# Two-layer graph network: 16 degree-row gathers issued in the first part, and scatter waits per tile in the last two octets

**Profile.** The page is one execution under the profiler, slowest core; times in us unless marked ns, Lnnn a source line. Parts: engine busy times, 40 slices in busy tenths (PEclk is TensorE's granted clock), DMA queues, the critical chain, the costliest instruction groups (busy, mean ns, idle before and its releaser), DMA issues.

```text
span 1789.5 us, 27428 instructions
## 1 busy us (share of the span) xinstructions
PE 1373.3 (77%) x8615; PEld 1056.0 (59%) x8615; DVE 1242.0 (69%) x2998; ACT 821.1 (46%) x1906; POOL 1251.0 (70%) x1211
## 2 busy tenths in 40 slices
PE   3799885567556688888877678967887887779993
PEld 1466553335434467767666556746777776657772
DVE  6999873138678866666667567856675676688883
ACT  0233324465455444444333233424565565566662
POOL 5888777477777777777077777547777567776733
PEclk9899997678788799999888889979898899899997
DMA  1232233687677467777576557854453544233431
GB/s 47 52 69 56 69 71 71 193 240 218 183 203 213 122 150 178 180 177 167 135 202 175 163 164 195 221 146 112 135 144 101 129 136 116 64 109 130 138 110 47
DMA packets 446072, 247.49 MB, mean 138 GB/s; under 512 B 363261, under 2 KB 391228, under 8 KB 445780
## 3 DMA queue, kind: packets, MB, share of 16 engines
q1 hardware_dynamic: 408168, 214.47, 43.6%
q0 software_dynamic: 37760, 31.26, 7.6%
HBM read 155.46 MB, written 91.69 MB: 138 GB/s over the span
## 4 chain that ended last, share of the span: by engine, by line
PE 37%; POOL 18%; issue 11%; ACT 7%; DVE 7%; DMA 1%; POOLq 0%; ACTq 0%; DVEq 0%; SPq 0%
POOL p_cio L2385 11%; POOL p_xs L2394 6%; PE bank_e L1391 5%; PE bank_fl L1380 4%; PE bank_e L1266 4%; PE bank_e L1243 3%; PE bank_d L1266 3%; PE bank_d L1281 2%; PE bank_d L1292 2%; PE bank_e L1527 2%; PE bank_e L1483 2%; PE bank_d L1254 2%; PE bank_e L1444 1%; PE bank_e L1416 1%; PE bank_e L1429 1%
## 5 line engine op out<-in xcount | busy, mean ns | idle before, releaser
L2394 POOL DMA_INDIRECT p_xs<-table_x,p_code_x x196 | 205.4, 1048 | 109.8 <-issue 57.6
L522 POOL DMA_INDIRECT p_own<-in_x_dram,p_dst_u x198 | 237.1, 1198 | 64.3 <-issue 60.0
L2456 POOL DMA_INDIRECT out_dram<-p_res,out_u x198 | 204.2, 1031 | 110.1 <-issue 62.8
L2394 POOL DMA_INDIRECT p_xs<-table_h,p_code_c x196 | 204.2, 1042 | 99.1 <-issue 59.4
L2385 POOL DMA_INDIRECT p_cio<-table_c,row_u x196 | 197.4, 1007 | 80.6 <-issue 59.4
L2394 POOL DMA_INDIRECT p_xs<-in_x_dram,src_u x196 | 197.7, 1009 | 59.7 <-issue 59.7
L620 PE MATMUL bank<-p_hot_hi,p_hot_lo 128*128 128x392 f16 x784 | 150.7, 341 | 21.0 <-DVE p_hot_hi L965 20.5
L620 PEld LDWEIGHTS bank<-p_hot_hi,p_hot_lo 128*128 128x128 f16 x784 | 76.0, 100 | 89.1 <-DVE p_hot_hi L965 35.0
L1266 PE MATMUL bank_d<-gW,p_h1T 128*128 128x128 f32 x784 | 112.9, 291 | 2.7 <-DVE p_h L2068 2.6
L1266 PEld LDWEIGHTS bank_d<-gW,p_h1T 128*128 128x128 f32 x784 | 106.7, 207 | 4.8 <-issue 4.0
L1292 PE MATMUL bank_d<-p_hsT,gW 128*128 128x512 f32 x196 | 103.9, 612 | 4.0 <-ACT p_hsT L1607 4.0
(11 more groups left out here) (379 smaller groups left out, 3680.6 us busy)
## 6 DMA issues: line engine op xcount, KB each, us to landing
p_seg<-seg_d SPq DMA_DIRECT2D x72, 512.0 KB, 5.3
p_xin<-in_x_dram SPq DMA_DIRECT2D x97, 256.0 KB, 3.1
out_dram<-p_ot SPq DMA_DIRECT2D x97, 256.0 KB
p_res<-in_edge_attr_dram SPq DMA_DIRECT2D x24, 512.0 KB
p_res<-dst_rows SPq DMA_DIRECT2D x24, 512.0 KB, 6.4
seg_d<-p_seg SPq DMA_DIRECT2D x24, 512.0 KB, 7.0
table_h<-p_res SPq DMA_DIRECT2D x48, 256.0 KB, 3.8
table_x<-p_res SPq DMA_DIRECT2D x48, 256.0 KB, 3.9
```

The costliest lines, as they stand in the source:

```text
L522: pool.indirect_dma_start(own[:, o % VO, t * D:(t + 1) * D], None, x, bass.IndirectOffsetOnAxis(ap=dst_u[:, n:n + 1], axis=0), bounds_chec ...
L2394: pool.indirect_dma_start(xs[:, g % VG, t * D:(t + 1) * D], None, table, bass.IndirectOffsetOnAxis(ap=rows[:, n:n + 1], axis=0), bounds_ch ...
L2456: pool.indirect_dma_start(out, bass.IndirectOffsetOnAxis(ap=out_u[:, n:n + 1], axis=0), res[:, n, :], None, bounds_check=last_node, oob_is ...
```

**Timings so far.**

| what | value |
|---|---|
| median of 3 runs | 1792.34 us |
| the profiled execution's own time | 1791.1 us |
| its span in the trace | 1789.5 us |
| TensorE busy | 1373.3 us, 77% |
| VectorE busy | 1242.0 us, 69% |
| GpSimd busy | 1251.0 us, 70% |
| ScalarE busy | 821.1 us, 46% |
| chain that ended last, by engine | PE 37%, POOL 18%, issue 11%, ACT 7%, DVE 7% |
| mean granted TensorE clock | 0.892 of full speed |

**Reference program.**

```python
h = relu(layernorm(x))
mask = (src != dst)
inv_out = rsqrt(segment_sum(mask, src) + 1)[:, None]     # degrees
inv_in  = rsqrt(segment_sum(mask, dst) + 1)[:, None]
for W, b in ((W1, b1), (W2, b2)):                        # layer 0
    hs  = h * inv_out
    agg = segment_sum(hs[src] * mask, dst) + hs
    h   = leaky_relu((agg * inv_in) @ W + b)
x = x + h
h = relu(layernorm(x))                                   # layer 1
w = ssp(ssp(radial @ W1 + b1) @ W2 + b2)
s = segment_sum(h[src] * w * edge_h, dst)
out = x + ssp(ssp(s / max(count(dst), 1) @ W3 + b3) @ W4 + b4)
```

**Change tried.** The degree rows of octets 0 and 1 (16 tiles) are gathered by GpSimd at the end of the first part, after its own 198 gathers and after the store of `table_c` has landed; `cio` and their semaphore live across both parts, and the second part's loop starts at octet 2. The store of `table_c` is issued two octets earlier. `chunks_due` holds a number for each tile: octets 0 to 22 still wait once, for their last tile, and each tile of octets 23 and 24 waits for its own chunk. SyncE confirms a chunk one tick after its store instead of two, and does so before the next chunk's store and not behind the next load.

```diff
@@ -130,8 +130,10 @@
         rc_slot = sb("rc_slot", [P, T2])
         root_rows = sb("root_rows", [P, 2, P])
         out_scale2 = sb("out_scale2", [P, NC])
-        chunks_due = sb("chunks_due", [1, NO], I32)
+        chunks_due = sb("chunks_due", [1, T2], I32)
         unsorted = sb("unsorted", [1, 1], I32)
+        cio = sb("cio", [P, T, CROW])
+        s_ci_first = ctx.enter_context(nc.semaphore("s_ci_first"))
 
 
         signals = []
@@ -290,6 +292,7 @@
         W_LOADS = 19
         IO_GROUPS = -(-NBLK // 8)
         DUE = 10
+        EARLY = 2
         signals = []
         with ExitStack() as ph:
             def sb(name, shape, dt=F32):
@@ -346,7 +349,7 @@
             lo_f = sb("lo_f", [P, 2, T])
             hi_f = sb("hi_f", [P, 2, T])
             row_f = sb("row_f", [P, 2, T])
-            due_f = sb("due_f", [1, NO], I32)
+            due_f = sb("due_f", [1, T - 1], I32)
             dst_last = sb("dst_last", [P, T + 1])
             prev_col = sb("prev_col", [P, 2])
             carr = sb("carr", [P, 2, P])
@@ -461,7 +464,7 @@
                             store_own(o)
                         if o == 5:
                             store_biases()
-                        if o == OWN_IN_HIST + 5:
+                        if o == OWN_IN_HIST + 3:
                             sp.wait_ge(s_cols, 1)
                             sp.dma_start(table_c.rearrange("(p r) k -> p (r k)", p=P),
                                          both[:].rearrange("p r k -> p (r k)")).then_inc(s_tst, 16)
@@ -523,6 +526,13 @@
                                 own[:, o % VO, t * D:(t + 1) * D], None, x,
                                 bass.IndirectOffsetOnAxis(ap=dst_u[:, n:n + 1], axis=0),
                                 bounds_check=last_node, oob_is_err=False).then_inc(s_own[o % VO], 16)
+                    last_c = pool.to_reg(P * NC - 1)
+                    pool.wait_ge(s_tst, 16)
+                    for n in range(EARLY * J):
+                        pool.indirect_dma_start(
+                            cio[:, n, :], None, table_c,
+                            bass.IndirectOffsetOnAxis(ap=row_u[:, n:n + 1], axis=0),
+                            bounds_check=last_c, oob_is_err=False).then_inc(s_ci_first, 16)
 
                 @block.tensor
                 def _(pe):
@@ -852,11 +862,10 @@
 
                     def step_due():
 
-                        link(dve.tensor_copy(due_f[:, 0:NO - 1],
-                                             dst_last[0:1, 1:(NO - 1) * J + 1].rearrange("o (n j) -> o n j", j=J)[:, :, J - 1]))
-                        link(dve.tensor_scalar(due_f[:, 0:NO - 1], due_f[:, 0:NO - 1], 10, None, ALU.logical_shift_right))
-                        dve.memset(chunks_due[:, NO - 1:NO], NBLK)
-                        dve.tensor_scalar(chunks_due[:, 0:NO - 1], due_f[:, 0:NO - 1], 1, NBLK, ALU.add, ALU.min)
+                        link(dve.tensor_copy(due_f[:], dst_last[0:1, 1:T]))
+                        link(dve.tensor_scalar(due_f[:], due_f[:], 10, None, ALU.logical_shift_right))
+                        dve.memset(chunks_due[:, T - 1:T2], NBLK)
+                        dve.tensor_scalar(chunks_due[:, 0:T - 1], due_f[:], 1, NBLK, ALU.add, ALU.min)
 
                     def step_total():
 
@@ -1038,7 +1047,7 @@
         HIST_LAST = NO + 2
         VS, VG, VX, VOUT = 3, 5, 8, 3
         LEAD = VX - 5
-        CONFIRM = 2
+        CONFIRM = 1
         A_LAST, C_LAST, D_LAST = NO + 2, NO + 1, NO + 3
         points = ([("B", k, i) for k in range(HIST_LAST) for i in range(2)] + [("AC", 0, 0)]
                   + [("C", k, i) for k in range(NO - 2) for i in range(4)] + [("CD", 0, 0)]
@@ -1100,7 +1109,6 @@
             assert taken[0] <= T2 * D - 13 * W
 
             seg = sb("seg", [P, VS, J, P])
-            cio = sb("cio", [P, T, CROW])
             spare = cio[:].rearrange("p t k -> p (t k)")
             fl_odd = spare[:, 0:T]
             ends2 = spare[0:D, T:3 * T].rearrange("p (k t) -> p k t", t=T)
@@ -1149,7 +1157,7 @@
             ot = sb("ot", [P, VOUT, W])
 
             s_init, s_zrow, s_perm = sem("s2_init"), sem("s2_zrow"), sem("s2_perm")
-            s_ci = [sem(f"s2_ci{j}") for j in range(5)]
+            s_ci = [s_ci_first] + [sem(f"s2_ci{j}") for j in range(1, 5)]
             s_er = [sem(f"s2_er{u}") for u in range(2)]
             s_eh = [sem(f"s2_eh{u}") for u in range(2)]
             s_rows = [sem(f"s2_rows{u}") for u in range(2)]
@@ -1838,12 +1846,12 @@
                         for m in parts[point]:
                             c = m // 3
                             if m % 3 == 0:
+                                if 0 <= c - 5 - CONFIRM < NBLK:
+                                    confirm(c - 5 - CONFIRM)
                                 if 0 <= c - 5 < NBLK:
                                     store_out(c - 5)
                                 if c + LEAD < NBLK:
                                     fetch_x(c + LEAD)
-                                if 0 <= c - 5 - CONFIRM < NBLK:
-                                    confirm(c - 5 - CONFIRM)
 
                     def edges(to, v, signal, o):
                         if o == NO - 1:
@@ -2006,8 +2014,9 @@
                         dense(("D", k, 3))
                     dense(("E", 0, 0))
                     for c in range(TICKS - 5, NBLK):
+                        confirm(c - CONFIRM)
                         store_out(c)
-                    for c in range(TICKS - 5 - CONFIRM, NBLK):
+                    for c in range(NBLK - CONFIRM, NBLK):
                         confirm(c)
                     sp.wait_ge(s_sc, 16 * T2)
 
@@ -2379,7 +2388,7 @@
                     last_x = pool.to_reg(SL2 + SLOTS - 1)
 
                     pool.wait_ge(s_init, 1)
-                    for o in range(NO):
+                    for o in range(EARLY, NO):
                         for t in range(nt(o)):
                             n = o * J + t
                             pool.indirect_dma_start(
@@ -2449,10 +2458,12 @@
 
                     for o in range(NO):
                         pool.wait_ge(S["res"], o + 1)
-                        pool.wait_ge(s_stored, pool.value_load(chunks_due[:, o:o + 1], min_val=1, max_val=NBLK))
-                        pool.sem_inc(s_turn, 1)
                         for t in range(nt2(o)):
                             n = o * J + t
+                            if o >= NO - 2 or t == 0:
+                                due = n if o >= NO - 2 else n + J - 1
+                                pool.wait_ge(s_stored, pool.value_load(chunks_due[:, due:due + 1], min_val=1, max_val=NBLK))
+                                pool.sem_inc(s_turn, 1)
                             pool.indirect_dma_start(
                                 out, bass.IndirectOffsetOnAxis(ap=out_u[:, n:n + 1], axis=0),
                                 res[:, n, :], None,
```

**Estimate beforehand.** GpSimd's queue of gathers was taken to set when stage A begins, and scatters behind the last dense store to set the end: 1792.3 - 18 (early gathers) - 7.5 (scatter waits) = about 1767 us, range 1758 to 1781.

**After the run.** Faster: a run takes 1.3% less time than it did.

The kernel after took 1768.53 us, the median of 4 runs (1766.95 to 1772.33), against 1793.64 us before (4 runs, 1788.96 to 1795.77). The ratio is 0.9867, with a 95% interval of 0.9841 to 0.9893, so 25.1 us were won between the medians, 19.2 to 28.5 by the interval. The profiled executions took 1769.03 us after and 1791.1 us before, 22.1 us apart, and their spans 1767.4 and 1789.5 us.

What follows compares the result with a forecast made beforehand.

Steps and rivals of the forecast that it cites:

- GpSimd's queue of gathers sets when stage A begins: Second part: GpSimd issues one gather each 1.30 us without a break; moving 16 into its idle 21.20 us gains 18 us.
- what the barrier gives back: End of first part: early gathers end at about 335, barrier about 2 us later, GpSimd ahead by about 19 us.
- VectorE's room to follow: Second part before stage A: VectorE's 27.6 us of waits leave room; the late gather covers up to 5.7 us unrecovered.
- The end: Last two octets' scatters: only four tiles need the last chunk, ending near 1774.5 instead of 1782.2, 7.7 us less.
- The fear that did not come true: Slower, chance 0.02: first gain lost, SyncE's confirmations ahead of loads expose 2.02 us at ten ticks, about 1807 us.

**Why the prediction was right.**

It forecast 1767 us and 25.5 us of gain; 1768.53 us and 25.1 us were measured between medians. The mechanism was right in both halves, and so was the size of each as far as the runs tell: the early gathers alone won 18.7 us between medians (11.5 to 21.9 by the interval) where 18 were forecast, and the new scatter waits and confirmations alone 6.7 us (1.1 to 9.0) where 7.5 were. That the sum came within half a microsecond is partly luck, since the interval of the gain is 19.2 to 28.5 us.

**The main cause of the gain: GpSimd's queue of gathers sets when stage A begins.** The prediction said that from the start of the second part on GpSimd issues gathers without a break, so that gathers taken out of that stretch bring stage A forward. That holds. With 16 of them moved into the idle end of the first part, the first gather of x starts 16.3 us earlier (592.35 to 576.03), stage A 15.5 us earlier and the last dense store 14.4 us earlier. Moving only 8 put the gathers of x 6.3 us and the median 6.6 us behind the kernel with 16, although its second part started 4.0 us sooner; moving 24 started the second part 11.7 us later than with 16 and left the time at 1770.19 against 1768.53 us. Were it the start of the second part that counts, the kernel with 8 would have been some 4 us faster than with 16 and that with 24 some 12 us slower. The earlier store of the table was not tried alone; the moved gathers account for the lead without it, as the next paragraph counts.

**The term that varies: what the barrier gives back.** The prediction took 2 us for the later start of the second part, so a lead of some 19 us for GpSimd, of which it counted 18. Between the profiled executions before and after, the start came 4.0 us later, 338.33 against 334.33 us, and the lead was 16.3 us. But another pair of traces reads otherwise. With only the scatter waits and confirmations changed, the gathers stand as in the kernel before, and the second part started at 336.47; with only the early gathers it started at 337.73, 1.3 us later. There the gathers of x came 19.2 us earlier (595.57 to 576.37) and stage A 19.3 us earlier (634.74 to 615.48). In both pairs the lead is the 20.8 us of moved gathers less the later start, to half a microsecond: 16.8 against 16.3 and 19.5 against 19.2. The forecast's 2 us lie between the two, so the runs do not show this term to be wrong; they show that it differs by some 3 us from one pair of traces to the other.

What the step left out is the time between the last gather and the next part. It had the gather's end about right (335; its row ends at 334.05) and put the next part some 1.2 us behind it, at 334.33 + 2. It started 4.3 us behind. Part of that is plain in the two rows of DMA activity of the kernel after, from 333 to 339 us in 40 slices of 0.15 us (busy tenths and GB/s):

```profile
DMA  0002000000021000000000000000000000000000
GB/s 0 0 1 7 1 1 0 0 0 0 0 5 5 1 1 0 0 0 0 0 0 0 0 0 0 0 0 0 0 0 0 0 0 0 0 0 0 0 0 0
```

The last early gather's packets run to about 335.2, 1.2 us after its row has ended. The Trainium skill, in Perfetto Trace Analysis, "DMA Instruction — SWDGE (GPSIMD)", says that such a row ends when the descriptors are written and not when the data has moved; this trace agrees, with those 1.2 us. The other 3.1 us, up to 338.33, no run here explains. A late last gather is not needed for it: with 8 early gathers, whose last row had ended 10.2 us before, the next part still started 6.3 us after SyncE had issued the first part's last store, where the kernel before took 3.3 us.

**VectorE's room to follow.** The prediction counted on its 27.6 us of waits for degree rows. They fell to 14.3 us, and with 24 early gathers to 3.3. So the room was there: 16.3 us of lead made 15.5 us at stage A, and 19.2 made 19.3 in the other pair. On the chain of the kernel after, the step into stage A is the landing of the fourth batch of degree rows and VectorE's work on it, and before it was a late gather of x. Which of the two it is does not hang on the change alone: with only the scatter waits and confirmations changed, the chain also passes through the fourth batch, and with 24 early gathers through a gather of x. Both come out of GpSimd's queue.

From stage A's first sum to the last dense store it is 1136.5 us before and 1137.6 after, which is why 15.5 us became 14.4. With each half alone it is 1138.0 and 1135.2 us, so 1.1 us lies within what executions differ by, and the gain was carried through the stages behind as forecast.

**The end.** The prediction estimated that only four scatters would need the last chunk, where fourteen had been held for it and ten had followed its landing, and reckoned 7.7 us, taken as 7.5 in its sum. The stretch from that store's landing to the last scatter's start fell from 12.4 to 4.7 us: 7.7 us. With this half alone the stretch was 4.7 us too and the kernel took 1788.38 us against 1795.08, 6.7 us less; with the early gathers alone it stayed at 12.4 us and the kernel took 1776.37 us.

**The fear that did not come true.** The strongest way to a slower kernel was that SyncE's confirmations, ahead of its loads, would expose the 2 us landing of a store at ten ticks. With early gathers alone and the confirmations where they had been, the last dense store went out at 1753.44; with the confirmations moved too, at 1752.42. From the start of the second part to that store, moving the confirmations made 1415.7 us into 1414.1 with the early gathers, and 1432.5 into 1433.5 without them. So they cost nothing that shows, far from the 20 us that this way was priced at.

**The sum.** In the two profiled executions the parts add up to 14.4 + 7.7 = 22.1 us, 3.4 less than forecast; the medians are 25.1 us apart, and the two halves alone won 18.7 + 6.7 = 25.4 us between medians. The profiles are one execution each, and the one before took 1791.1 us where its median is 1793.64. The interval, 19.2 to 28.5 us, holds all three.

**What to carry to other kernels.**

Where one engine issues a long queue in program order, look for its idle time before the queue starts: work moved there is worth what it takes out of the queue, less what the barrier then waits, and only as far as that idle time goes (24 gathers, which overran it, won nothing more: 1770.19 us against 1768.53 with 16). At the end of a kernel, count how many issues stand behind the last landing, and let each wait only for what it overwrites: ten issues became four, and 1.29 us each was the price.

**What the runs showed of the hardware.**

GpSimd takes as long for a gather of 128 rows of 12 bytes as for one of 128 rows of 256 bytes: 1011 and 1009 ns in the mean on the page of the kernel after, with 0.30 us between two of them. So a queue of such gathers is counted in issues, not in bytes.

With gathers at its end, the first part handed over late: the next part started 4.3 us after the last gather's row had ended with 16 early gathers (334.05 to 338.33) and 5.4 us with 24 (344.61 to 350.00). Where a store ended the part instead, SyncE's issue of it in the kernel before ended at 330.66 + 0.36 = 331.0 and the next part started 3.3 us later. That the last gather alone makes the difference is not shown: with 8 early gathers the last row ended at 324.19 and SyncE's last store was issued by 328.07, and the next part started at 334.35, 6.3 us after the store. What holds the hand-over when gathers were issued there stays open.
